# A four-batch softmax attention stage written out instead of looped, with two value stacks

### What does this kernel compute?

```python
def _L1_xattn_ref(query, key_value, Wq, bq, Wk, bk, Wv, bv, Wo, bo):
    D_MODEL = 256
    NUM_HEADS = 16
    HEAD_DIM = D_MODEL // NUM_HEADS
    B, S, _ = query.shape
    T = key_value.shape[1]
    Q = query @ Wq.T + bq
    K = key_value @ Wk.T + bk
    V = key_value @ Wv.T + bv
    ...
    scale = 1.0 / np.sqrt(HEAD_DIM).astype(np.float32)
    scores = jnp.einsum('bhsd,bhtd->bhst', Q, K) * scale
    attn = jax.nn.softmax(scores, axis=-1)
    ctx = jnp.einsum('bhst,bhtd->bhsd', attn, V)
    ctx = ctx.transpose(0, 2, 1, 3).reshape(B, S, D_MODEL)
    return ctx @ Wo.T + bo
...
x = x + _L1_attn_ref(_layernorm(x, axis=-1), ...)
x = x + _L1_xattn_ref(_layernorm(x, axis=-1), ctx_2048, ...)
x = x + _L1_ffn_ref(_layernorm(x, axis=-1), ...)
```

### What does the change do?

The function `passes` no longer makes a hardware loop: Python writes out all four batches, so batch numbers, semaphore values and addresses are constants. There are two value stacks, chosen by the parity of the batch; VectorE writes value plus bias straight into the stack's 16-column pieces, and the copies on ScalarE, `v_ahead` and their semaphore go. TensorE waits for the values themselves (`v_ready`); VectorE waits, from batch 2 on, until the batch two before has added its last tile. GpSimd clears two stacks and writes two sets of ones at the start of the stage, and VectorE's first value waits for that.

```diff
--- before.py
+++ after.py
@@ -1397,14 +1397,13 @@
         qT = sb("c_qT", [P, TOK, P, 2])
         s_in, s_tanh = sb("s_in", [P, 4]), sb("s_tanh", [P, 4])
         x4_ahead, x4, x5, x6 = (sb(n, [P, TOK, DIM]) for n in ("x4_ahead", "x4", "x5", "x6"))
-        v_ahead = sb("v_ahead", [P, CTILES, DIM])
         k_full = sb("k_full", [P, K_SLOTS, CHUNK])
         k_part = sb("k_part", [P, K_SLOTS, PARTS, CHUNK], BF16)
         q_part = sb("q_part", [P, PARTS, KT, SEQ], BF16)
 
 
-        v_all = sb("c_v", [P, CTILES, HEADS * (HD + 1) + 32 - HD - 1])
-        v_sb = v_all[:, :, 0:HEADS * (HD + 1)].rearrange("p t (h e) -> p t h e", e=HD + 1)
+        v_all = [sb(f"c_v{n}", [P, CTILES, HEADS * (HD + 1) + 32 - HD - 1]) for n in range(2)]
+        v_sb = [v[:, :, 0:HEADS * (HD + 1)].rearrange("p t (h e) -> p t h e", e=HD + 1) for v in v_all]
         k_stack = sb("k_stack", [P, 2, GROUP, CTX], BF16)
         ones_row = sb("ones_row", [PARTS, CTX], BF16)
         q_stack = sb("q_stack", [P, HEADS, SEQ], BF16)
@@ -1417,7 +1416,7 @@
         attT = sb("attT", [P, GROUPS, SEQ])
         gu = sb("gu", [P, IT, SEQ])
 
-        const_in, set_, v_set, v_end_set, ones_in = (sig(n) for n in ("c_const_in", "c_set", "v_set", "v_end_set", "c_ones_in"))
+        const_in, set_, v_set, ones_in = (sig(n) for n in ("c_const_in", "c_set", "v_set", "c_ones_in"))
         ahead_step, behind_step, max_step = sig("ahead_step", 15), sig("behind_step", 5), sig("max_step", 4 * GROUPS)
         pool_ahead, pool_behind = sig("pool_ahead", 4), sig("pool_behind", 1)
         behind_done, stored = sig("behind_done", 1), sig("c_stored", 16)
@@ -1425,7 +1424,7 @@
         k_psum, k_full_ready, k_rest_ready, k_part1_ready, k_parts_ready = (sig("c_" + n, 2 * CHUNKS) for n in (
             "k_psum", "k_full_ready", "k_rest_ready", "k_part1_ready", "k_parts_ready"))
         k_written = [sig(f"k_written{n}", 16 * 2 * CHUNKS // K_SLOTS) for n in range(K_SLOTS)]
-        v_psum, v_ready, v_copied = sig("c_v_psum", 7), sig("c_v_ready", 7), sig("v_copied", 2)
+        v_psum, v_ready = sig("c_v_psum", 7), sig("c_v_ready", 7)
         stats_ready, rstd_ready = sig("c_stats_ready", 3), sig("c_rstd_ready", 4)
         norm_ready, lnT_psum, lnT_ready = (sig("c_" + n, 2) for n in ("norm_ready", "lnT_psum", "lnT_ready"))
         b_stats_ready, b_rstd_ready, b_norm_ready, b_lnT_psum, b_lnT_ready = (sig("behind_" + n, 1) for n in (
@@ -1530,10 +1529,8 @@
         def passes(eng, ahead_of, body, behind_of):
 
             ahead_of(0)
-            body(0, True, True)
-            with eng.Fori(1, BATCH - 1) as i:
-                body(i, False, True)
-            body(BATCH - 1, False, False)
+            for i in range(BATCH):
+                body(i, i == 0, i < BATCH - 1)
             behind_of(BATCH - 1)
 
         def wide(t):
@@ -1700,9 +1697,10 @@
                         ahead_step_at(i, s)
                         if s == 7:
                             pool.wait_ge(*norm_ready(i, 1))
-                            pool.memset(v_all[:], 0.0).then_inc(v_set.sem, 1)
-                            pool.wait_ge(v_set.sem, 1)
-                            pool.memset(v_sb[:, :, :, HD:HD + 1], 1.0).then_inc(v_set.sem, 1)
+                            for n in range(2):
+                                pool.memset(v_all[n][:], 0.0).then_inc(v_set.sem, 1)
+                                pool.wait_ge(v_set.sem, 2 * n + 1)
+                                pool.memset(v_sb[n][:, :, :, HD:HD + 1], 1.0).then_inc(v_set.sem, 1)
 
                 def behind(i):
                     root_of_var(i, b_stats_ready, b_rstd_ready, 1, TOK, eps, pool_behind, 1)
@@ -1760,11 +1758,6 @@
                         act.wait_ge(*k_rest_ready(i, u + 1))
                         act.copy(k_part[:, sl, 1, 0:m], k_full[:, sl, 0:m]).then_inc(k_part1_ready.sem, 1)
 
-                def copy_v(i, g0, g1):
-                    act.wait_ge(*v_ready(i, 7))
-                    act.copy(v_sb[:, :, g0 * GROUP:g1 * GROUP, 0:HD],
-                             v_ahead[:, :, g0 * GROUP * HD:g1 * GROUP * HD].rearrange("p t (h e) -> p t h e", e=HD)).then_inc(v_copied.sem, 1)
-
                 def behind_step_at(i, s):
                     if s == 83:
                         act.wait_ge(*b_lnT_psum(i, 1))
@@ -1806,13 +1799,8 @@
                                 copy_u(*preceding(i, g))
                             if t == 4 and not (first and g == 0):
                                 copy_den(*preceding(i, g))
-                            if s == 4 and not first:
-                                copy_v(i, 3, 4)
                             if more:
                                 ahead_step_at(i + 1, s)
-                            if s == 81 and more:
-                                act.wait_ge(*tiles_added(i, 3 * PAIRS))
-                                copy_v(i + 1, 0, 3)
                             if not first:
                                 behind_step_at(i - 1, s)
                     
@@ -1821,9 +1809,6 @@
                         if s == 15:
                             act.wait_ge(const_in.sem, 16 * len(consts_list))
                         ahead_step_at(i, s)
-                    act.wait_ge(v_set.sem, 2)
-                    copy_v(i, 0, 3)
-                    copy_v(i, 3, 4)
 
                 def behind(i):
                     copy_u(i, GROUPS - 1)
@@ -1924,12 +1909,15 @@
                         dve.tensor_tensor(q_part[:, 2], q_full, q_part[:, 1], ALU.subtract).then_inc(q_parts_ready.sem, 1)
                     if s - 2 in V_AT[::2]:
                         b = V_AT[::2].index(s - 2)
-                        if b == 0 and (not isinstance(i, int) or i >= 1):
-                            dve.wait_ge(*v_copied(i, 0))
+                        if b == 0 and i == 0:
+                            dve.wait_ge(v_set.sem, 4)
+                        if b == 0 and i >= 2:
+                            dve.wait_ge(*tiles_added(i - 2, GROUPS * PAIRS))
                         dve.wait_ge(*v_psum(i, b + 1))
                         for t in range(2 * b, min(2 * b + 2, CTILES)):
                             m = rows(t)
-                            last = dve.tensor_tensor(v_ahead[0:m, t, :], kv_bank(i, b)[0:m, t % 2 * DIM:(t % 2 + 1) * DIM], bv[0:m], ALU.add)
+                            last = dve.tensor_tensor(v_sb[i % 2][0:m, t, :, 0:HD], kv_bank(i, b)[0:m, t % 2 * DIM:(t % 2 + 1) * DIM].rearrange("p (h e) -> p h e", e=HD),
+                                                     bv[0:m].rearrange("p (h e) -> p h e", e=HD), ALU.add)
                         last.then_inc(v_ready.sem, 1)
 
                 def behind_step_at(i, s):
@@ -2028,9 +2016,7 @@
                     for s in steps_alone:
                         ahead_step_at(i, s)
                         if s == 9:
-                            dve.memset(v_ahead[:, CTILES - 1, :], 0.0).then_inc(v_end_set.sem, 1)
                             dve.wait_ge(const_in.sem, 16 * len(consts_list))
-                            dve.wait_ge(v_end_set.sem, 1)
                     chunk_maxes(i, 0, range(MAXES))
                     max_parts(i, 0)
                     max_row_copy(i, 0)
@@ -2071,7 +2057,7 @@
                         transposed(bank[5], lnx).then_inc(lnT_psum.sem, 1)
                     elif s == 13:
                         pe.wait_ge(*lnT_ready(i, 1))
-                        if not isinstance(i, int):
+                        if i >= 2:
                             pe.wait_ge(*x5_ready(i - 1, 0))
                         tokens_out(bank[4], w["FWq"], lnT, (0,))
                     elif s == 14:
@@ -2237,10 +2223,10 @@
                         pe.wait_ge(*prob_ready(i, g * STEPS + min(4 * b + 4, STEPS)))
                     if tile == 0 and (g >= 1 or not first):
                         pe.wait_ge(*den_copied(i, g))
-                    if tile == 0 and g in (0, GROUPS - 1):
-                        pe.wait_ge(*v_copied(i, 1 if g == 0 else 2))
+                    if tile == 0 and g == 0:
+                        pe.wait_ge(*v_ready(i, 7))
                     for h in range(GROUP):
-                        last = pe.matmul(bank[6][32 * h:32 * h + 32, 0:SEQ], v_all[0:m, tile, (g * GROUP + h) * (HD + 1):(g * GROUP + h) * (HD + 1) + 32],
+                        last = pe.matmul(bank[6][32 * h:32 * h + 32, 0:SEQ], v_all[i % 2][0:m, tile, (g * GROUP + h) * (HD + 1):(g * GROUP + h) * (HD + 1) + 32],
                                          probs[0:m, (g * PAIRS + b) % 2, h, tile % 2, :], start=(tile == 0), stop=(tile == CTILES - 1))
                     if tile % 2 == 1 or tile == CTILES - 1:
                         last.then_inc(tiles_added.sem, 1)
```

### What does the profiler show before the change?

The page is one execution under the profiler, slowest core; times in us unless marked ns, Lnnn a source line. Parts: engine busy times, 40 slices in busy tenths (PEclk is TensorE's granted clock), DMA queues, the critical chain, the costliest instruction groups (busy, mean ns, idle before and its releaser), DMA issues.

```text
span 1373.0 us, 20408 instructions
## 1 busy us (share of the span) xinstructions
PE 1158.1 (84%) x7136; PEld 748.2 (54%) x7136; DVE 813.4 (59%) x1724; ACT 593.4 (43%) x1123; POOL 267.6 (19%) x245
## 2 busy tenths in 40 slices
PE   3789898966989999996878889887998879988886
PEld 2355555544878888885424435443654436543455
DVE  2745455444567777775466846774676746766622
ACT  2232424222265555553414455544543445445530
POOL 3300000002455555533500031001300012000000
PEclk9899999995999999998878999998999989999997
DMA  9010100002111111101371043323322233233000
GB/s 316 1 49 1 48 1 1 1 0 70 47 47 47 47 47 47 39 28 64 89 138 26 24 90 73 91 37 66 90 42 78 37 66 92 41 90 52 8 9 8
DMA packets 63787, 73.71 MB, mean 54 GB/s; under 512 B 12265, under 2 KB 50346, under 8 KB 63682
## 3 DMA queue, kind: packets, MB, share of 16 engines
q1 hardware_dynamic: 60690, 66.45, 19.6%
q10 hardware_dynamic: 2992, 5.90, 1.2%
HBM read 59.69 MB, written 12.46 MB: 53 GB/s over the span
## 4 chain that ended last, share of the span: by engine, by line
PE 21%; issue 12%; DVE 12%; DMA 3%; SPq 2%; ACT 1%; POOL 1%; DVEq 0%; POOLq 0%; ACTq 0%
DVE chunk_max L1970 7%; PE c_bank L2243 3%; PE c_bank L2229 3%; PE c_bank L2055 3%; PE c_bank L2205 3%; PE c_bank L2137 3%; PE c_bank L2149 2%; DMA q_stack<-max_row 2%; PE c_bank L2187 1%; DVE c_den L1997 1%; PE c_bank L2160 1%; SPq L1587 1%; PE c_bank L2096 1%; SPq L1593 1%; DMA q_parts<-q_part 1%
## 5 line engine op out<-in xcount | busy, mean ns | idle before, releaser
L1798 ACT ACTIVATE probs<-c_bank 128x512 f32<-128x512 f32 x384 | 224.2, 599 | 285.3 <-PE c_bank L2229 282.5
L1970 DVE TENSOR_REDUCE chunk_max<-c_bank 128x1 f32<-128x512 f32 (+1 forms) x512 | 264.7, 568 | 134.8 <-PE c_bank L2205 133.0
L2205 PE MATMUL c_bank<-k_stack,q_stack 96*128 96x512 bf16 (+1 forms) x512 | 173.4, 367 | 27.8 <-DVE chunk_max L1970 21.8
L2229 PE MATMUL c_bank<-q_stack,k_stack 99*128 99x256 bf16 (+1 forms) x832 | 160.0, 283 | 36.6 <-DMA q_stack<-max_row 23.9
L2229 PEld LDWEIGHTS c_bank<-q_stack,k_stack 99*128 99x128 bf16 (+1 forms) x832 | 74.1, 102 | 125.3 <-issue 41.0
L2243 PE MATMUL c_bank<-probs,c_v 128*32 128x256 f32 (+1 forms) x1664 | 118.9, 401 | 3.2 <-ACT c_den L1787 1.9
L998 PE MATMUL b_bank<-lnT_hi,w_hi 128*128 128x512 f32 x256 | 104.7, 409 | 7.4 <-DVE h_full L1232 6.7
L2205 PEld LDWEIGHTS c_bank<-k_stack,q_stack 96*128 96x128 bf16 x512 | 52.0, 103 | 97.8 <-DVE chunk_max L1970 73.1
L999 PE MATMUL b_bank<-lnT_lo,w_hi 128*128 128x512 f32 x256 | 102.8, 402 | 0.0
L1000 PE MATMUL b_bank<-lnT_hi,w_lo 128*128 128x512 f32 x256 | 102.6, 401 | 0.0
L1049 POOL TENSOR_TENSOR h_lo<-h_full,h_hi 128x512 fp32r<-128x512 f32 x64 | 85.7, 1340 | 68.8 <-ACT h_hi L1096 68.8
(11 more groups left out here) (277 smaller groups left out, 2155.3 us busy)
## 6 DMA issues: line engine op xcount, KB each, us to landing
k_stack<-k_parts SPq DMA_DIRECT2D x96, 128.0 KB, 4.3
k_parts<-k_part SPq DMA_DIRECT2D x24, 384.0 KB, 3.0
k_stack<-k_parts SPq DMA_DIRECT2D x96, 72.1 KB, 2.7
c_ctxT<-in_ctxT SPq DMA_DIRECT2D x4, 1601.0 KB, 6.8
landing<-in_gateT SPq DMA_DIRECT2D x8, 512.0 KB, 4.0
landing<-in_upT SPq DMA_DIRECT2D x8, 512.0 KB, 4.9
landing<-in_downT SPq DMA_DIRECT2D x8, 512.0 KB, 5.8
a_ctxT<-in_ctxT SPq DMA_DIRECT2D x2, 1601.0 KB, 9.6
```

The costliest lines, as they stand in the source:

```text
L1798: act.activation(probs[:, (g * PAIRS + b) % 2, t % 4].rearrange("p t s -> p (t s)"), score_bank(g, t)[:], ACT.Exp).then_inc(prob_ready.sem, 1)
L1970: dve.tensor_reduce(chunk_max[:, u % (2 * GROUP), c:c + 1], bank[MAX_BANKS[n % 3]][:, 0:width(c)], AX.X, ALU.max).then_inc(max_read.sem, 1)
L2205: pe.matmul(bank[MAX_BANKS[n % 3]][:, 0:width(c)], q_stack[0:STACK, g * GROUP + h, j * P:(j + 1) * P], k_stack[0:STACK, g % 2, h, c * CHUN ...
L2229: last = pe.matmul(score_bank(g, t)[0:m, e * SEQ:(e + 1) * SEQ], k_stack[0:DEEP, g % 2, h, tile * P:tile * P + m], q_stack[0:DEEP, g * GRO ...
```

### How long did it take before?

| | |
|---|---|
| time, median of 3 runs | 1375.59 us (1375.36 to 1378.21) |
| the profiled execution's own time | 1374.81 us |
| its span | 1373.0 us |
| PE busy | 1158.1 us, 84% |
| DVE busy | 813.4 us, 59% |
| ACT busy | 593.4 us, 43% |
| POOL busy | 267.6 us, 19% |
| mean granted clock of PE | 0.934 |
| instruction queues q8 and q14 | 60 and 45 packets, 1.35 MB in all |

### What happened to the run time?

The edit saved 0.75% of the run time.

The changed kernel took 1366.62 us (median of 4 runs, 1363.87 to 1368.90) against 1376.85 us of the kernel before (median of 4, 1375.36 to 1378.21). The ratio is 0.9925, with a 95% interval of 0.9901 to 0.9949, so 10 us less (7 to 14). In a second set of 12 runs of the changed kernel and 35 of the kernel before the ratio was 0.9942 (0.9915 to 0.9970), 8 us less (4 to 12). In that set the ratios come with their intervals and are not the quotients of the two medians given beside them, from which they differ by up to 2.4 us. The forecast had been 5.8 us less.

A forecast was written before the change was run, and what follows sets the result against it. TensorE was taken to set the pace in the last stage, so its standing still counted. 1.7 + 0.5 + 3.0 + 0.6 = 5.8 us off 1375.6 gave 1369.8 us, likely range 1365.5 to 1374.0 us.

The forecast's parts named there:

- The back edge: Loop's jump back, last stage: TensorE's 2.00 us wait should fall to the loop exit's 0.33 us, about 1.7 us less.
- the clock behind it: Batch 2 after the stop: granted clock 0.94 against 0.96; up to 1.0 us may come back, counted 0.5 us.
- The large copies: ScalarE's 2.30 us value copy at step 81, three times between batches: counted 1.0 us each, 3.0 us less.
- The small copies: ScalarE's shorter value copies at step 4: counted 0.2 us each, 0.6 us less in all.
- The copies of batch 0 itself: Batch 0's own value copies: said to lie under the row maxima and give nothing.
- The register values: Loop register values in the bodies: no other price seen, since the bodies are otherwise paced by matmuls.
- The second clearing: GpSimd's added clearing, 3.22 + 0.45 us: said to fit into its 8.83 us of idling and cost nothing.
- the pieced writes: VectorE's additions written into the stack's pieces: said only to change their place of writing, no time counted.
- The way to the slower side: Longer instruction streams or slower pieced writes hold TensorE: 0.05 us on 104 steps of three batches, 15.6 us, 1385 us; slower 0.08.

### Why was the prediction right, and where its sum was off?

**The main cause.** Two gains stand side by side, both measured between TensorE's own score steps at full clock. The large value copy on ScalarE held TensorE up at three batch changes: with the loop gone already, leaving it out took the 13 steps that hold it from 15.65 to 14.25 us at the first, and from 20.41 to 19.64 and 19.65 us at the other two, 2.9 us together. The long back edge of the hardware loop, taken once, cost 2.1 us: with the loop alone written out, the piece that holds it went from 23.32 to 21.19 us. The loop's register work adds a little. In the six other pieces of 13 steps inside the loop's two batches that ran at full clock with the loop and without, it is 0.00 to 0.13 us each, 0.3 us together, and the pieces just before and just after the loop gained 0.2 us more: 0.5 us in all. The sum is 2.9 + 2.1 + 0.5 = 5.5 us. Fitted over the runs, at the same mean clock, the changed kernel is 5.9 us shorter (4.7 to 7.0; an estimate). The medians differ by more, 10.2 us less in one set of runs (7 to 14) and 8.0 us less in another (4 to 12), and what they have beyond 5.9 us goes with the granted clock, 0.934 against 0.931 on average in the larger set, a difference that is not clear of the noise. The forecast was 5.8 us less, with a range that held the time.

**The back edge: the mechanism right, the two sizes off.** The forecast took the 2.00 us that TensorE stood at the edge, left 0.33 us of it, and added 0.5 us for the clock behind it. All of the 2.0 us went, not 1.7: the 0.33 us left was a misreading, since that row was a weight load, and the matmul itself had no idle time there, nor has it after the change. Behind the edge the clock lay at 1.2 GHz for 6.8 us, in every profiled kernel in which a long back edge was left and in none of the others at that place, and the 13 steps there took 19.98 us against 18.60 us, 1.4 us more. But whether any of this stays gained isn't shown: with the loop alone written out the next stretch took 44.52 us at a clock of 0.92, where it had been 42.29 us at full clock, and in one of two nearly equal kernels without the edge the clock was low for longer over the whole batch (23.9 us) than with it (20.5 us). The 0.5 us of the forecast is neither confirmed nor refuted.

**The edge is that of all engines.** The forecast argued with TensorE's stop alone. With only TensorE's program written out the stretch between marks that holds the edge took 42.82 us, as before (42.87 us): ScalarE stood 1.88 us and VectorE 2.86 us at their own edges, and TensorE then waited 2.73 us for VectorE. So TensorE's loop alone does not bring the gain; which of the others have to go with it was not tried.

**The large copies: right.** Counted 3.0 us, measured 2.9 us with the loop gone and 3.2 us with the loop in place (1.42 + 0.91 + 0.91 us). It was not 1.0 us each, though: the first gave 1.4 us and the others 0.8 us, and the even count hit the sum by luck. After the change the value matmul behind the last of them has no idle time, where it had 0.84 us.

**The small copies: wrong, worth nothing.** Counted 0.2 us each, 0.6 us in all. The first 13 steps of a batch, which hold one, took 18.47 us in batch 1, 18.60 us in batch 2 and 17.78 us in batch 3 with it (all written out), and 18.47, 18.59 and 17.79 us without, at full clock; ScalarE has room there. The copies of batch 0 itself had been put at nothing: from the stage's start to its first scores it took 83.2 us with them (all written out) and 83.0, 83.1 and 83.7 us without, which shows no gain.

**The register values: wrong, they have a small price.** The forecast saw none. It is the 0.5 us above, 0.0 to 0.13 us for 13 steps. Where only TensorE's program was written out, the steps with the large copy took 20.42 us, as with all written out (20.41 us) and not as before (20.48 us), so there it is TensorE's own register work.

**The sum came out near, in part by luck.** The 5.8 us forecast stand beside the fitted 5.9 us at the same clock, but 0.6 us of it (the small copies) were never there, the 0.5 us for the clock are not shown, and 0.4 us more at the edge and 0.5 us of register work stand in their place.

**The second clearing and the pieced writes: right as far as seen.** GpSimd, which had idled 8.83 us there, still idled 5.41 us behind the second clearing. VectorE's addition took 0.41 us into pieces of 16 columns as into a plain buffer.

**The way to the slower side did not come.** A longer stream of instructions was feared; with constants in place of register work the executed stream is shorter, 18900 instead of 20408 instructions, and three packets of instructions came in over the 20 us around the edge, where there had been eleven. The Trainium skill, Runtime: NRT & Kernel Launch, section "Instruction fetch mechanics", says that instructions are prefetched in sequence, and that a taken branch whose target lies outside the current two pages has to fetch the target page before execution goes on. The traces agree: the jump back over a batch stood 2.00 us with eleven packets around it, and a two-pass loop around a single wait, put at the same place, stood not at all.

**What stays open.** That the stop causes the low clock right behind it is argued from where it appears, in the three profiled kernels with a long edge and at that place in none of the others; no run changed the stop's length alone. How much the register work costs in the stretches with dips of the clock was not measured, nor why a change moves those dips, and so the part of the measured gain that goes with the clock has no cause shown. That the stop is the fetching of instructions is what the packets and the short edge speak for; the fetch itself was not changed alone.

### What carries over to other kernels?

A hardware loop with few passes over a long body can cost a stop at the jump back: here 1.5 to 2.0 us on TensorE, 1.9 us on ScalarE and 2.9 us on VectorE, and register work that came to 0.1 us or less in most pieces of 20 us. Writing out one engine's program alone gained nothing, since TensorE then waited for another engine's edge. A copy on an engine that is idle half the time still costs when it stands just ahead of what TensorE needs; look at the place, not at the share. Where the clock's dips move from run to run, compare stretches between the same marks at the same granted clock, with the marks on the engine that sets the pace: a mark on another engine showed 0.50 us where TensorE itself had gained 0.07 us. And look at the next stretch too, since a dip that is gone from one can turn up there.

### What did the runs show that had not been expected?

Two kernels whose streams differ by 15 of 18926 instructions had medians of 1378.06 and 1373.05 us (12 runs each), and the kernel before alone ranged from 1371.06 to 1388.32 us in 35 runs. The dips of the granted clock differ in place and number between them, while pieces of TensorE's steps at full clock repeat to 0.02 us. A loop of one pass was no loop of registers at all: its values came out as constants. And the writing out of the loop did not take low clock away in sum as far as the profiles show: between two kernels without the edge the time at 1.2 GHz within one batch ranged from 17.1 to 23.9 us.
